# Experts and second layer in one block, with a new beginning, routing and last outputs

**Profiler page.** One profiled execution on the slowest core, in us unless ns is written; L12 is line 12 of the kernel. 1 busy time (PEld: TensorE's weight loads), 2 busy tenths in 40 slices (PEclk: granted clock), 3 DMA queues, 4 the chain that ended last, 5 costly groups with the idle time before them and its releaser, 6 DMA issues. The chain is left out here.

```text
span 860.7 us, 18210 instructions
## 1 busy us (share of the span) xinstructions
PE 792.9 (92%) x6116; PEld 692.5 (80%) x6116; DVE 605.0 (70%) x1469; ACT 462.4 (54%) x1003; POOL 465.6 (54%) x501
## 2 busy tenths in 40 slices
PE   6789999999999999999999887998999999829997
PEld 5677988888888888888888666788788889728996
DVE  4676767677776676776776764884878889507996
ACT  4565565575565656556555542562355555305763
POOL 0366564556556656555655662442227776524665
PEclk9999999999999999999999988797899999967999
DMA  6402012012102102101100102611325555435653
GB/s 224 135 2 61 14 62 74 24 40 74 49 12 72 49 12 72 59 26 48 61 24 14 38 13 85 232 33 47 137 99 129 140 153 112 54 51 181 200 177 97
DMA packets 51932, 68.57 MB, mean 80 GB/s; under 512 B 8751, under 2 KB 46119, under 8 KB 50727
## 3 DMA queue, kind: packets, MB, share of 16 engines
q1 hardware_dynamic: 45735, 59.51, 21.6%
q0 software_dynamic: 6144, 8.39, 5.5%
HBM read 51.11 MB, written 16.78 MB: 79 GB/s over the span
## 5 line engine op out<-in xcount | busy, mean ns | idle before, releaser
L640 POOL TENSOR_TENSOR a_prob<-a_prob,a_negmax 128x480 f32<-128x480 f32 x128 | 123.7, 988 | 203.0 <-DVE a_negmax L811 203.0
L583 ACT ACTIVATE a_prob<-a_prob,a_rstd_b 128x240 f32<-128x240 f32 x256 | 112.9, 490 | 81.9 <-POOL a_prob L640 80.2
L648 POOL TENSOR_TENSOR a_prob<-a_prob,a_rden 128x480 f32<-128x480 f32 x128 | 123.8, 989 | 1.6 <-DVE a_rden L821 1.6
L682 DVE TENSOR_TENSOR a_otl<-ap_pv,a_oth 128x512 fp32r<-128x512 f32 x64 | 44.2, 691 | 111.5 <-ACT a_oth L574 111.5
L802 DVE TENSOR_TENSOR a_prob<-ap_sim,a_bias 128x480 f32<-128x480 f32 x128 | 77.6, 647 | 6.2 <-PE ap_sim L437 6.2
L437 PEld LDWEIGHTS ap_sim<-a_kt,a_qt 64*128 64x128 f32 x1024 | 62.1, 187 | 23.8 <-issue 22.7
L343 PE MATMUL ap_job<-a_xth,a_wqhi 128*128 128x256 f32 x256 | 77.3, 302 | 2.8 <-ACT a_v L544 1.7
L450 PE MATMUL ap_t<-ident,a_prob 128*120 128x128 f32 x512 | 69.6, 278 | 9.4 <-POOL a_prob L648 9.4
L811 DVE TENSOR_REDUCE a_negmax<-a_prob 128x4 f32<-128x480 f32 x128 | 76.8, 641 | 0.0
L819 DVE TENSOR_REDUCE a_den<-a_prob 128x8 f32<-128x960 f32 x64 | 73.0, 1141 | 1.9 <-POOL a_prob L648 1.9
L437 PE MATMUL ap_sim<-a_kt,a_qt 64*128 64x120 f32 x1024 | 73.9, 284 | 0.0
(11 more groups left out here) (317 smaller groups left out, 2265.7 us busy)
## 6 DMA issues: line engine op xcount, KB each, us to landing
expert_raw<-in_we SPq DMA_DIRECT2D x8, 1536.0 KB, 7.8
a_xt<-in_xt SPq DMA_DIRECT2D x16, 256.0 KB, 3.4
a_xin<-in_x SPq DMA_DIRECT2D x16, 256.0 KB, 4.1
a_xres<-in_x SPq DMA_DIRECT2D x16, 256.0 KB, 2.8
x<-a_x SPq DMA_DIRECT2D x16, 256.0 KB, 4.2
xn<-a_xn SPq DMA_DIRECT2D x16, 256.0 KB, 2.2
l_x<-x SPq DMA_DIRECT2D x16, 256.0 KB, 3.4
l_xr<-x SPq DMA_DIRECT2D x16, 256.0 KB, 2.7
```

The source lines that it names most:

```text
L583: last = nc.scalar.activation(ap, ap, ACT.Exp, scale=rstd_x[b.par][:, t:t + 1])
L640: nc.gpsimd.tensor_tensor(ap, ap, negmax[g % 2][:, odd, :].unsqueeze(2).to_broadcast([P, TT * 2, J]), ALU.add).then_inc(shifted, 1)
L648: nc.gpsimd.tensor_tensor(ap, ap, rden[g % 2][:, odd, :].unsqueeze(2).to_broadcast([P, TT * 2, J]), ALU.mult).then_inc(normed, 1)
```

**Old kernel.**

- time, median of 3 runs: 861.26 us (859.87 to 862.56)
- time of the profiled execution: 862.67 us, span 860.7 us
- TensorE matmul (PE): 792.9 us busy, 92%
- TensorE weight load (PEld): 692.5 us, 80%
- VectorE (DVE): 605.0 us, 70%
- ScalarE (ACT): 462.4 us, 54%
- GpSimd (POOL): 465.6 us, 54%
- granted TensorE clock: 0.72 from 750 to 775 us, 0.81 from 775 to 800, 0.74 from 580 to 600

**Reference program.**

```python
x = x + _L0_xattn_ref(_layernorm(x), ctx_1024, mask, Wq, Wkv, Wout, b_out)   # 16 heads of 64, softmax over 120 keys
x = x + _L0_ffn_ref(_layernorm(x), Wg, W1, W2, W3)                           # 8 experts, each takes its 512 best tokens
x = x + _L1_xattn_ref(_layernorm(x), ctx_1024, ctx_1024, fside, fside, fside, ...)  # one head, side bias
x = x + _L1_ffn_ref(_layernorm(x), weight, aux_weight1, aux_weight2, bias)   # tanh of three products

def _L0_ffn_ref(x, Wg, W1, W2, W3):
    scores = (x_flat @ Wg.T).T
    top_vals, token_idx = jax.lax.top_k(scores, capacity)        # capacity 512 of 4096 tokens
    token_w = jax.nn.softmax(top_vals, axis=-1)
    xg = x_flat[token_idx]
    h = jax.nn.silu(jnp.einsum('eic,ehc->eih', xg, W1)) * jnp.einsum('eic,ehc->eih', xg, W3)
    y = jnp.einsum('eih,ech->eic', h, W2) * token_w[..., None]
    out = jnp.zeros_like(x_flat).at[token_idx.reshape(-1)].add(y.reshape(-1, c))
```

**Modification.** The identity is made inside the first attention's block. TensorE runs nine small matmuls before its first input is there; the weight pieces lie contiguous in DRAM and are loaded in another order, and the low parts of the value weights are made by GpSimd. In the routing the last filler runs before the second batch of one-hot matmuls, all one-hots are made there, and so are three low parts for expert 1. The second layer becomes five functions, called at the end of the experts' programs in the same block; its tiles lie in the homes of the experts' tiles and its PSUM banks are the experts'. Its row loads wait for the scatters' semaphores. The last expert's outputs are evicted and scattered by quarters, each in a PSUM bank of its own, and TensorE runs ten fillers of 128x512 after them.

```diff
 # first_attention: the beginning
+        WARM = 9
...
             load_context(Batch(0, 0))
-            for name in ("k0", "k1", "k2", "k3"):
-                load_piece(name)
+            load_piece("k0")
+            load_piece("k1")
             load_rows(Batch(0, 0))
+            load_piece("k2")
+            load_piece("k3")
+            load_piece("v0")
...
+            load_piece("v1")
             load_x(Batch(0, 1))
-            load_piece("v0")
-            load_piece("v1")
...
-            pe.wait_ge(average_set, 1)
+            pe.wait_ge(consts_set, AVERAGE)
+            for n in range(WARM):
+                nc.tensor.matmul(sim_ps[n % 2][:, 0:P], average[:, :], average[:, :], start=True, stop=True)
             for n in range(4):
                 pe.wait_ge(w_in[PIECES[n]], 16)
...
+            pool.memset(ident[:, :], 0.0).then_inc(consts_set, 1)
+            pool.wait_ge(consts_set, IDENT - 1)
+            pool.affine_select(out=ident[:, :], in_=ident[:, :], compare_op=ALU.not_equal, fill=1.0, base=0,
+                               pattern=[[-1, P]], channel_multiplier=1).then_inc(consts_set, 1)
+
+            def lower_values(name):
+                pool.wait_ge(w_hi, PIECES.index(name) + 1)
+                nc.gpsimd.tensor_tensor(piece(name, 1), raw(name), piece(name, 0).bitcast(F32), ALU.subtract).then_inc(wv_lo, 1)
...
+            lower_values("v0")
+            lower_values("v1")
             rsqrt(0, Batch(0, 0))
...
+            rest_x(Batch(0, 0))
             centre("q0")
             centre("q1")
-            rest_x(Batch(0, 0))
...
-        make_identity(nc, ident)
...
-        "wqt": rows_first(a["L0_xattn_Wq"]), "wkt": rows_first(wk), "wvt": rows_first(wv), "wot": rows_first(a["L0_xattn_Wout"]),
+        "wqt": in_pieces(rows_first(a["L0_xattn_Wq"]), 4), "wkt": in_pieces(rows_first(wk), 4), "wvt": in_pieces(rows_first(wv), 2), "wot": rows_first(a["L0_xattn_Wout"]),
 # route
-        THREES = (0, 0, 0, 0, 0, 0, 1, 4, 5, 2, 2, 6, 5, 6, 5, 6, 4, 3, 15, 7, 9)
+        THREES = (0, 0, 0, 0, 0, 0, 0, 3, 4, 2, 2, 6, 5, 6, 5, 6, 4, 3, 16, 18)
...
+            for part in (5, 6, 7):
+                lower_expert(part)
...
             one_hots(1, cnt_ps[0])
-            fill(ROUNDS + 3)
             spread_out(1, cnt_ps[1])
...
-            one_hot(4)
+            for e in range(4, E):
+                one_hot(e)
             own_blocks(1, cnt_ps[0])
             read_slots(1, cnt_ps[1])
-            one_hot(5)
 # second_layer: its tiles and its loads
+    raw0, raw1, gates_home, xg0, xg1, hid0, hid1 = homes
+    side, sided, att = tiles(raw0, 0, [P, TT, J], 4), tiles(raw0, 4 * TT * J, [P, TT, J], 2), tiles(raw0, 6 * TT * J, [P, TT, J], 2)
+    pt, = tiles(raw0, 8 * TT * J, [J, S], 1)
+    x2, xr = tiles(raw1, 0, [P, TT, D], 4), tiles(raw1, 4 * TT * D, [P, TT, D], 2)
+    x3 = tiles(gates_home, 0, [P, TT, D], 4)
+    pre, res = tiles(xg0, 0, [P, TT, D], 2), tiles(xg1, 0, [P, TT, D], 2)
+    xt = tiles(hid0, 0, [P, KD, S], 1) + tiles(hid1, 0, [P, KD, S], 1)
...
+    xt_ps, (sim_ps, pt_ps, pv_ps, ff_ps) = banks[0:2], banks[2:]
...
+        sp.wait_ge(raws_read, E - 1)
+        for n in range(4):
+            sp.dma_start(side[n][:, :, :], side_view[n]).then_inc(side_in[n], 16)
+        for n in range(2):
+            sp.wait_ge(scattered[n], 16 * QT * (E // 2))
+        loop(sp, body, LAGS + 2)
 # experts_and_second_layer
+        quarters = (y_ps[0], u_ps[0], y_ps[1], g_ps[0])
...
                 for q in range(QT):
-                    if q % 2 == 0:
+                    if e == E - 1:
+                        pool.wait_ge(y_done, 2 * e + q + 1)
+                    elif q % 2 == 0:
                         pool.wait_ge(y_done, 2 * e + q // 2 + 1)
...
             scatter(E - 1)
-            pool.wait_ge(added[1], 16 * QT * (E // 2))
+            second_gpsimd(pool)
...
             down(E - 1, 1)
+            pe.wait_ge(t_hi, 2 * E)
+            pe.wait_ge(t_lo, 2 * E)
+            for n in range(10):
+                nc.tensor.matmul(t_ps[n % 2][:, :], ident[:, :], wg[:, 0:2, :].rearrange("p e c -> p (e c)"), start=True, stop=True)
+            second_tensor(pe)
...
+                if isinstance(e, int) and e == E - 1:
+                    for q in range(QT):
+                        act.wait_ge(y_made, 2 * e + (q + 1))
+                        nc.scalar.mul(y[c][:, q, :], quarters[q][:, 0:D], weight[c][:, q:q + 1]).then_inc(y_done, 1)
+                    return
...
             rest(0, 0)
-            late_one_hot(2)
-            late_one_hot(3)
```

More of the change, by code:

```diff
@@ L160, in first_attention @@
         job_ps = [ps("job0"), ps("job1")]
+        WARM = 9
         PIECES = ("q0", "q1", "q2", "q3", "k0", "k1", "k2", "k3", "v0", "v1", "o0", "o1")
         w_in = {n: sem("w_in_" + n) for n in PIECES}
-        small_in, average_set, mean_made, centred = sem("small_in"), sem("average_set"), sem("mean_made"), sem("centred")
+        small_in, consts_set, mean_made, centred = sem("small_in"), sem("consts_set"), sem("mean_made"), sem("centred")
+        AVERAGE, IDENT = 1, 4
         w_hi, w_lo = sem("w_hi"), sem("w_lo")
@@ L170, in first_attention @@
         mask_in = sem("mask_in")
-        half_set = sem("half_set")
+        wv_lo = sem("wv_lo")
         ctx_hi, ctx_lo, bias_set = sem("ctx_hi"), sem("ctx_lo"), sem("bias_set")
@@ L289, in load_piece @@
                 src = {"q": io["wqt"], "k": io["wkt"], "v": io["wvt"], "o": io["wot"]}[name[0]]
-                src = src[:, 4 * int(name[1]):4 * int(name[1]) + 4, :] if name[0] == "o" else src[:, :, columns(name)]
+                src = src[:, 4 * int(name[1]):4 * int(name[1]) + 4, :] if name[0] == "o" else src[:, int(name[1])]
                 if name[0] == "o":
-                    sp.wait_ge(w_lo, PIECES.index("v" + name[1]) + 1)
+                    sp.wait_ge(wv_lo, int(name[1]) + 1)
                 sp.dma_start(raw(name), src).then_inc(w_in[name], 16)
@@ L303, in _ @@
             load_context(Batch(0, 0))
-            for name in ("k0", "k1", "k2", "k3"):
-                load_piece(name)
+            load_piece("k0")
+            load_piece("k1")
             load_rows(Batch(0, 0))
+            load_piece("k2")
+            load_piece("k3")
+            load_piece("v0")
+            sp.dma_start(mask8[:, :], io["mask"].rearrange("(a b) j -> a (b j)", a=1).to_broadcast([P, B * J])).then_inc(mask_in, 16)
+            load_piece("v1")
             load_x(Batch(0, 1))
-            load_piece("v0")
-            load_piece("v1")
-            sp.dma_start(mask8[:, :], io["mask"].rearrange("(a b) j -> a (b j)", a=1).to_broadcast([P, B * J])).then_inc(mask_in, 16)
             load_rows(Batch(0, 1))
@@ L374, in job @@
                 bank, p = job_bank(beta, g, n), b.par
-                if not b.at_least(1) and kind in "qkv":
+                if not b.at_least(1) and kind in "qk":
                     pe.wait_ge(w_lo, PIECES.index(f"{kind}{part}") + 1)
+                if not b.at_least(1) and kind == "v":
+                    pe.wait_ge(wv_lo, part + 1)
                 if kind == "v":
@@ L404, in job @@
                     if not b.at_least(1):
-                        pe.wait_ge(w_lo, len(PIECES))
+                        pe.wait_ge(w_lo, len(PIECES) - 2)
                     if final(b):
@@ L443, in transposes @@
                 n = nth(b, g)
+                if not (g or b.at_least(1)):
+                    pe.wait_ge(consts_set, IDENT)
                 for odd in range(2):
@@ L485, in block_of @@
                         last.then_inc(mean_made, 1)
-                    if b.real():
+                    if b.real() and (g or b.at_least(1)):
                         sim(b, g1)
@@ L496, in block_of @@
                         output(beta.shift(-1), None, g, g + 1)
+                    if not beta.at_least(0) and g == GROUPS - 1:
+                        sim(beta.shift(1), 0)
                     for n in jobs(beta, g)[ahead:]:
@@ L532, in _ @@
             lead("k0")
+            lead("k1")
             def job(beta, g, n):
@@ L595, in block_of @@
                         exps(b, g1, 0)
+                    if not beta.at_least(0) and g == 1:
+                        lead("v0")
                     job(beta, g, 1)
@@ L603, in block_of @@
                     if not beta.at_least(0):
-                        for name in (("k1",), ("k2", "k3"), ("v0", "v1"), ())[g]:
+                        for name in (("k2", "k3"), ("v1",), (), ())[g]:
                             lead(name)
-                        if g == 1:
+                        if g == 2:
                             lead_x(Batch(0, 1))
@@ L620, in _ @@
         def _(pool):
-            pool.memset(average[:, :], 1.0 / D).then_inc(average_set, 1)
-            pool.memset(neghalf[:, :], -0.5).then_inc(half_set, 1)
-            pool.wait_ge(half_set, 1)
+            pool.memset(average[:, :], 1.0 / D).then_inc(consts_set, 1)
+            pool.memset(neghalf[:, :], -0.5).then_inc(consts_set, 1)
```

(60 more changed lines are left out.)

589 lines of the change are left out of this document (286 added, 303 removed).

**Forecast.** The prediction saw no single bottleneck, but three seams where TensorE, busy 92% of the span, idles or runs slow. Its terms, 9.5 + 3 + 2 + 0.5 = 15 us, gave 846 us, range 839 to 853.

**Effect.** New time over old: 0.9829, so faster.

The changed kernel takes 845.98 us (median of 4 runs, 845.53 to 846.96) where the kernel before takes 860.57 us in the runs beside it: a ratio of 0.9829, 95% interval 0.9808 to 0.9850. The profiled execution takes 845.73 us with a span of 843.9 us. The trace before has a span of 860.7 us, so the two traces differ by 16.8 us. Executions of one kernel spread by 1.4 to 4 us, so milestones within a trace are told with more confidence than differences of a microsecond between medians.

What follows compares the result with a forecast made beforehand.

Steps and rivals of the forecast that it cites:

- the seam: Between the last expert and the second layer: prompt row load, earlier scatters and held clock, summed in the prediction to about 9.5 us.
- the row load behind the block end: Between experts and second layer: with one block, the first row load follows the last scatter's landing, about 5.4 us gone.
- The fillers hold the clock: Start of the second layer: filler matmuls hold TensorE's granted clock after the last expert, put at 3 us.
- Last outputs by quarters: End of the last expert: eviction by quarters lets the first scatter leave sooner, the four staying back to back, 1.3 us.
- The beginning: Kernel start: first projection some 3.5 us sooner, part lost again in the first batch, counted as 3 us.
- The routing and the late one-hots: Routing and experts' start: filler moved ahead gives 2 us, two late one-hots leaving the experts 0.5 us.
- The forecast of the other side: Fillers at half clock behind a late scatter, first attention batches stalling on GpSimd-lowered values: 864 us; slower given 0.02.

**Why the prediction was right in its time and wrong in its parts.**

The prediction was 846 us, and 845.98 us was measured. That close a hit is luck: of five terms two were about right, and the errors of the others and a cost not seen cancelled. By its own terms the seam was also worth 9.7 us (5.4 + 1.3 + 3) and not 9.5.

**The main cause, the row load behind the block end: right.** The step said that one block takes 5.4 us out between the last scatter's landing and the first row load. The trace shows 5.2 us less (9.17 us from issue to load before, 3.93 after). Of the time before, GpSimd's drain took 4.95 us, from 765.8 us on. With only the block end put back the kernel took 853.33 us, the load came 9.23 us after the scatter's issue, and the clock's gain was gone too. This is the main cause of the outcome, since it carries the next one: together, less what the merged block's own end costs, 6.6 us by that trace, 5.8 by the ratios and 7.4 by the medians.

**The fillers hold the clock: right in kind, a little small.** Ten filler matmuls behind the last expert were to keep TensorE's clock up until the layer's rows come, for 3 us. The first result of the layer comes 15.90 us after the first transposes instead of 20.04, at a granted clock of 1.00 instead of 0.73. Without the ten fillers, after 8.22 us of idle, it took 19.36 us at 0.76, and the kernel 849.66 us. The term measures 3.5 to 4.1 us. It hangs on the first cause: with the fillers but a block end behind them TensorE idled for 3 to 5 us and the first result again took 19.3 to 19.8 us.

**Last outputs by quarters: right in kind, smaller here.** Evicted by quarters, the last expert's outputs were to leave 1.3 us sooner; it is 0.8 us by the trace (last expert's weights, the exponentials of its scores on ScalarE, to the last scatter's issue: 8.22 us before, 7.44 after). The first scatter does leave early, but the second then waits 0.62 us for its quarter, so the four are not back to back, as the step had assumed. The clock is behind it: the matmuls of these outputs fell to the half level at 743.4 us (granted 0.50 from 744 to 746 us, 0.42 us each instead of 0.28). In the kernel with the old routing put back they stayed at the full level, the four left back to back, and the stretch took 6.94 us, 1.3 us less than before the change. The old pairs were not tried alone.

**The beginning: mis-sized by half.** Of a first block without the identity matrix, warming matmuls and a new order of the weights, the step expected the first projection 3.5 us sooner (3.1 by the trace), "part is lost again in the first batch", 3 us in all. On balance nothing was lost; more was won, above all because TensorE's wait of 2.8 us for the keys' copy in the first batch went away with the new order (with the old beginning it was back, 2.76 us). The first store goes out 5.1 us sooner and the routing begins 5.5 us sooner. With the old beginning alone the kernel took 852.25 us (ratio 0.9879 instead of 0.9829), 4 to 6 us more.

**The routing and the late one-hots: the step that failed.** The last filler moved ahead of the second one-hot matmuls was to give 2 us, and two one-hots moved from the experts into the routing 0.5 us. With the old routing alone the kernel took 846.12 us, the same time. The filler's new place does save 1.6 to 1.8 us up to the first expert's transposes, but what follows gives it back.

First, the step read a one-hot of 4.39 us beside GpSimd's subtractions as a cost that the change removes. The change moved it: a one-hot of 4.87 us now stands beside three subtractions of 3.72 us in the routing, and TensorE waits 1.9 us for what comes behind it. With the old routing in the new kernel the two happened to miss each other by half a microsecond. The two long one-hots began 0.33 and 0.59 us before the subtractions and ended 0.3 and 0.6 us after them, where the same forms take 0.42 and 0.68 us with no such subtraction beside them. What holds the one engine up beside the other is not shown by the runs.

Second, the experts then start at half clock (eight transposes in 1.94 us at a granted clock of 0.50; 1.06 us with the old routing), which gives 0.4 us back up to the first expert's weights. Third, in the second expert a VectorE subtraction takes 3.44 us beside GpSimd's bias additions, as it did before the change (3.32 us); with the old routing it took 0.69 us, and the second expert 19.13 us instead of 20.91.

The two traces still differ by 3.7 us in routing and experts' start. Of these, 1.8 us lie before the first expert's transposes and 1.9 us between them and its weights: there TensorE was busy for 20.32 us instead of 21.54, at a granted clock of 0.81 instead of 0.79, and idle for 1.49 instead of 2.21. The mean granted clock from the routing to the last expert's weights was 0.91 before and 0.92 after, but 0.93 with the old routing in the new kernel, so the new order of the routing isn't what raised it. What raised it stays open.

**A cost not seen.** Nothing in the prediction stood for the kernel's end, where the merged block gives back 2.6 us: its end waits 2.8 us for GpSimd after the last store has landed, 0.2 before. GpSimd's DRAIN record at that end takes 6.28 us, before 1.38. With it left out the wait was 0.2 us and the kernel took 843.76 us (a ratio of 0.9812 instead of 0.9829). The end waited 2.6 us longer when GpSimd had issued indirect DMAs since its last drain, even though the last of them had landed 80 us earlier.

The sum as measured between the two traces: 5.2 + 4.1 + 0.8 at the seam, 5.5 at the beginning, 3.7 between the routing and the last expert (of which the old routing put back shows no net share), less 2.6 at the end: 16.7 us, or 16.8 without the rounding. The medians give 14.6 us, as executions of one kernel spread by 1.4 to 4 us.

The forecast of the other side, fillers at half clock behind a late scatter and an attention that stalls on the value weights, did not happen: the fillers ran at the full clock (8.75 us), and TensorE waited 0.6 us for those weights.

**What to carry to other kernels.**

When a stage reads back what indirect DMAs of the stage before have written, wait for their semaphores in one program and not at a block end: the block end cost 5.3 us beyond the landing, and the low clock behind the idle time (granted 0.73 to the first result) another 4 us. The fillers paid where they reached up to the transposes (granted 1.00, first result after 15.90 us); with 3.13 us of idle behind them it was 0.76 and 19.33 us. And look for what a block end did that still has to be done: the drain moved from the seam to the kernel's end, where leaving it out, with every DMA waited for by its semaphore, took 2.5 us off the end (846 to 844 us by the medians). An instruction moved out of one collision can land in another, as the one-hots did here (4.39 us before, 4.87 after): look for what the other engine does where it now stands.

**What the runs showed of the hardware.**

- GpSimd's drain has a price that is carried over. With an indirect DMA issued since the last drain, a kernel's end waited 2.8 us for it in five of five traces, without one 0.2 us in two of two; with the drain left out it was 0.2 us. The DRAIN record took 6.28 us in those five, 1.38 in those two, GpSimd's last addition (1.26 us) inside each; at the seam, behind the last scatter's landing, it took 4.95 us in two of two. Whether it is the indirect DMAs or other work of GpSimd in the experts' block that it pays for was not separated.
- A block end without GpSimd's drain still cost 3.4 us between a landed DMA and the next block's first load. TensorE's drain stood until its fillers had ended, at 758.6 us, and the load followed at 758.94. What such an end costs without fillers was not tried.
- The granted clock fell to the half level after TensorE had idled 3.13 us behind 8.7 us of dense matmuls (four transposes in 1.12 us at a granted clock of 0.50, the fillers ahead of them at 1.00). Shorter idle time went both ways: behind the last expert's projections TensorE idled 2.58 us in the kernel before and 2.59 us with the old routing put back, and stayed at the full level (0.28 us each); in the changed kernel it idled 2.66 us there and with the block end put back 2.59 us, and the matmuls that followed fell to the half level (0.41 to 0.42 us each) 0.7 and 1.0 us after they had begun. The length of the idle time alone didn't tell which it would be.
- A VectorE instruction of 0.42 or 0.68 us took 4.39 and 4.87 us when it overlapped a row of three GpSimd subtractions, and one of 0.69 us took 3.44 us beside two GpSimd additions. Each time it had started 0.3 to 0.6 us before them, and it ended 0.3 to 0.6 us after the last of them. Whether the two meet was decided by shifts of half a microsecond.
